# A hand-built stage order replaced by one list that mixes experts into attention

**Trace summary.** How to read it: one execution, slowest core, us unless ns; L and a number is a source line. 1 busy time by engine, 2 the same in 40 slices (tenths; PEclk the granted TensorE clock), 3 DMA queues, 4 the chain that set the end, 5 groups by cost and what they waited for, 6 DMA issues and landing times.

```text
span 176.3 us, 2380 instructions; the slowest of 8 cores (160.7 to 176.3 us)
## 1 busy us (share of the span) xinstructions
PE 135.1 (77%) x755; PEld 88.4 (50%) x755; DVE 95.3 (54%) x263; ACT 63.0 (36%) x123; POOL 89.9 (51%) x90
## 2 busy tenths in 40 slices
PE   5389296362765437939979499999999859999992
PEld 2156253251554215717735286666666536666640
DVE  0575988937699974788706042994233305222221
ACT  3055915822602557744324101232324211222211
POOL 8702500944994874925545370555522537555520
PEclk9999859855555555585899966999999999999999
DMA  5966642262600000000475524700199999970002
GB/s 139 258 192 175 159 128 83 80 137 44 243 1 2 4 1 5 0 0 13 56 155 137 137 99 130 242 0 0 10 70 141 140 157 156 152 197 0 0 4 60
DMA packets 11678, 16.33 MB, mean 93 GB/s; under 512 B 1130, under 2 KB 6250, under 8 KB 11538
## 3 DMA queue, kind: packets, MB, share of 16 engines
q1 hardware_dynamic: 11246, 15.40, 40.7%
q10 hardware_dynamic: 420, 0.79, 1.6%
HBM read 14.73 MB, written 1.38 MB: 91 GB/s over the span
## 4 chain that ended last, share of the span: by engine, by line
PE 46%; DVE 20%; DMA 14%; issue 11%; POOL 4%; ACT 3%; SPq 0%; DVEq 0%; POOLq 0%; ACTq 0%
PE bank L434 13%; PE bank L450 6%; PE bank L451 6%; PE bank L452 6%; DMA gate_b<-gate_scr 6%; DVE q_diag L842 5%; POOL gated_hid L983 4%; DMA ctx_s<-in_ctxT 4%; DMA q_diag<-maxT_s 3%; DVE row_max L861 3%; PE bank L507 2%; PE bank L524 2%; PE bank L472 2%; PE bank L466 2%; DVE neg_max L867 2%
## 5 line engine op out<-in xcount | busy, mean ns | idle before, releaser
L983 POOL TENSOR_TENSOR gated_hid<-probs_h,gate_b 128x512 f32<-128x512 f32 x32 | 40.6, 1278 | 41.6 <-DMA gate_b<-gate_scr 25.7
L908 DVE TENSOR_TENSOR probs_h<-probs_l,bank 128x512 f32<-128x512 f32 x32 | 22.0, 688 | 49.5 <-PE bank L452 31.7
L450 PE MATMUL bank<-x_h,w_h 128*128 128x512 f32 x68 | 41.8, 614 | 0.1
L434 PE MATMUL bank<-gated_hid,w_s 128*128 128x512 f32 x68 | 35.6, 613 | 6.2 <-POOL gated_hid L983 6.2
L682 ACT ACTIVATE probs_l<-bank 128x512 f32<-128x512 f32 x34 | 20.2, 595 | 54.6 <-DVE probs_h L908 33.2
L451 PE MATMUL bank<-x_h,w_l 128*128 128x512 f32 x68 | 28.4, 418 | 0.0
L452 PE MATMUL bank<-x_l,w_h 128*128 128x512 f32 x68 | 28.2, 415 | 0.0
L434 PEld LDWEIGHTS bank<-gated_hid,w_s 128*128 128x128 f32 x68 | 12.7, 192 | 12.2 <-POOL gated_hid L983 8.4
L967 POOL TENSOR_TENSOR probs_l<-probs,probs_h 128x512 f16<-128x512 f32 x16 | 18.5, 1176 | 0.4 <-ACT probs_h L654 0.3
L450 PEld LDWEIGHTS bank<-x_h,w_h 128*128 128x128 f32 x68 | 13.9, 204 | 9.3 <-DVE probs_h L908 4.3
L451 PEld LDWEIGHTS bank<-x_h,w_l 128*128 128x128 f32 x68 | 13.8, 203 | 8.9 <-issue 7.5
(11 more groups left out here) (110 smaller groups left out, 191.3 us busy)
## 6 DMA issues: line engine op xcount, KB each, us to landing
gate_b<-gate_scr SPq DMA_DIRECT2D x4, 1024.0 KB, 20.6
gate_b<-gate_scr SPq DMA_DIRECT2D x2, 1280.0 KB, 27.9
w_s<-in_w2T SPq DMA_DIRECT2D x1, 1088.0 KB, 6.3
gate_b<-gate_scr SPq DMA_DIRECT2D x2, 512.0 KB, 10.3
gate_b<-in_w1T SPq DMA_DIRECT2D x2, 320.0 KB, 5.7
gate_b<-in_w3T SPq DMA_DIRECT2D x2, 320.0 KB, 7.0
x_s<-in_x SPq DMA_DIRECT2D x2, 256.0 KB, 5.9
gate_b<-gate_scr SPq DMA_DIRECT2D x2, 256.0 KB, 6.9
```

The costliest lines, as they stand in the source:

```text
L434: pe.matmul(bank[Y[c]][:, 0:CH], w2_s[:, w, :], gated_hid[f % GATED][:, :], start=(s == 0), stop=(s == STEPS - 1)).then_inc(w2_mm, 1)
L450: pe.matmul(dst[:, :], hi[:, w, :], x2_h[:, at], start=True, stop=False)
L908: dve.tensor_tensor(dst[:, :], silu[f % 2][:, :], bank[H3[f % 2]][:, :], ALU.mult).then_inc(f_hid, 1)
L983: pool.tensor_tensor(gated_hid[f % GATED][:, :], hid[f % 2][:, :], gate_b[:, e, :], ALU.mult).then_inc(f_gated, 1)
```

**Timings so far.**

| what | measured |
|---|---|
| median of 3 runs | 176.94 us (176.49 to 178.5) |
| the profiled execution | 178.09 us; span of its slowest core 176.3 us |
| TensorE busy, mean clock of that core | 135.1 us, 0.826 |
| VectorE, GpSimd, ScalarE busy | 95.3, 89.9, 63.0 us |
| granted clock, 40 to 70 us | 0.50 |
| granted clock, 110 to 170 us | 1.00 |
| first st of quarter four starts (line 524) | 68.71 us |
| last pv (line 545) ends | about 82.5 us |
| one ACT_TABLE_LOAD | 1.28 us |

**Computes.**

```python
# x, ctx: (128, 64, 128); 16 heads of 8; mask all ones
x = x + tanh(g_xattn) * xattn(layernorm(x), ctx, ctx, mask)   # softmax over 64 keys
h = layernorm(x).reshape(-1, 128)
logits = h @ gate_w.T                       # 16 experts
_, sel = top_k(logits + expert_bias, 4)
g = scatter(softmax(logits[sel]))           # 0 for experts that are not chosen
routed = sum(g[:, e] * (silu(h @ w1[e].T) * (h @ w3[e].T)) @ w2[e].T for e in range(16))
shared = (silu(h @ sw1.T) * (h @ sw3.T)) @ sw2.T
out = x + tanh(g_ffn) * (shared + routed)
```

**Modification.** The helper `attend` and the table are gone, and `schedule()` returns a list. The step "ffn" falls into "up1" (first up projection and silu), "up3" (second up projection, product and gating) and "down"; each has its own place in the list. Steps of the first 17 experts stand between attention steps of quarters three and four. The up projections take three PSUM banks in turn in the first half and four in the second; silu and hid get buffers of their own instead of the memory of the probabilities. The hand-placed load of ScalarE's silu table is gone, so silu and exp alternate as the list has them. The output of the first half comes at the end.

```diff
+ORDER = [
...
+    ("ln2_stats", 0), ("ln2_stats", 1), ("ln2_scale", 0), ("w_rest", 1), ("ln2_scale", 1), ("x2T", 0),
+    ("x2T", 1), ("x2_rest", 0), ("v_sum", 2), ("x2_rest", 1), ("logits", 0), ("diag", 2), ("diag", 3),
+    ("up1", 0), ("router", 0, 0), ("up1", 1), ("router", 0, 1), ("router", 0, 2), ("scores", 8), ("scores", 9),
+    ("router", 0, 3), ("router", 0, 4), ("router", 0, 5), ("gexp", 0), ("w_high", 2), ("router", 0, 7),
+    ("up3", 0), ("w_rest", 2), ("w_high", 3), ("max", 8), ("max", 9), ("w_rest", 3), ("gateT", 0),
+    ("v_split", 2), ("max", 10), ("max", 11), ("up3", 1), ("scores", 10), ("scores", 11), ("scores", 12),
+    ("scores", 13), ("up1", 2), ("neg", 2), ("up1", 3), ("maxT", 2), ("max", 12), ("scores", 14), ("max", 13),
+    ("scores", 15), ("max", 14), ("down", 0), ("st", 8), ("max", 15), ("st", 9), ("neg", 3), ("st", 10),
+    ("up3", 2), ("maxT", 3), ("st", 11), ("norm", 4), ("up3", 3), ("pv", 8), ("pv", 9), ("up1", 4), ("st", 12),
+    ("st", 13), ("down", 1), ("down", 2), ("pv", 10), ("pv", 11), ("norm", 5), ("st", 14), ("st", 15),
+    ("ln2_stats", 2), ("up3", 4), ("down", 3), ("pv", 12), ("norm", 6), ("norm", 7), ("up3", 5), ("pv", 13),
+    ("up1", 5), ("up1", 6), ("pv", 14), ("pv", 15), ("ln2_scale", 2), ("ln2_stats", 3), ("up3", 6), ("up3", 7),
...
+    ("up1", 31), ("up3", 31), ("up3", 32), ("up1", 32), ("up1", 33), ("y", 0), ("up3", 33), ("down", 25),
+    ("down", 26), ("down", 27), ("down", 28), ("down", 29), ("down", 30), ("down", 31), ("down", 32),
+    ("down", 33), ("out", 0), ("y", 1), ("out", 1),
+]
...
-        silu, hid = ([m[:, 2 * i:2 * i + 2, :].rearrange("p r n -> p (r n)").bitcast(F32) for i in range(2)]
-                          for m in (probs_l, probs_h))
+        silu, hid = ([sb(f"{n}{i}", [128, CH]) for i in range(2)] for n in ("silu", "hid"))
...
+        H_RINGS = ((0, 1, 2), (0, 1, 2, 4))
+        ST_BANKS = ((0, 1), (6, 5))
...
+        def h_bank(f, which):
+
+            c, s = divmod(f, STEPS)
+            return H_RINGS[c][(2 * s + which) % len(H_RINGS[c])]
...
-                if step == "ffn":
-                    s, = more
-                    f = STEPS * n + s
...
+                if step == "up1":
+                    up(n, 0)
+                if step == "up3":
+                    up(n, 1)
+                if step == "down":
+                    down(n)
```

More of the change, by code:

```diff
@@ L41 @@
 GATED = 5
+LAG = 3
+GEXP_SILU = (False, True)
 GATE_GROUPS = ((0, 1), (1, 3), (3, 7), (7, 11), (11, EXPERTS))
@@ L56 @@
           "ids": EXPERTS, "gateT": EXPERTS, "wq": DIM, "wk": DIM, "bq": 1, "bk": 1}
[L59 to L88, removed]
@@ L91, in schedule @@
-def schedule():
[L93 to L119, removed]
@@ new lines @@
+ORDER = [
+    ("ln1_stats", 0), ("ln1_scale", 0), ("k_fast", 0), ("ln1_stats", 1), ("xT", 0), ("q_fast", 0),
+    ("k_slow", 1), ("k_slow", 2), ("diag", 0), ("q_slow", 1), ("scores", 0), ("w_high", 0), ("q_rest", 1),
+    ("k_rest", 1), ("scores", 1), ("w_rest", 0), ("max", 0), ("scores", 2), ("w_high", 1), ("max", 1),
+    ("scores", 3), ("max", 2), ("v", 0), ("max", 3), ("v", 1), ("small", 0), ("neg", 0), ("maxT", 0),
+    ("v_sum", 0), ("q_stack", 1), ("ln1_scale", 1), ("k_stack", 1), ("v_split", 0), ("v_sum", 1), ("xT", 1),
+    ("diag", 1), ("st", 0), ("st", 1), ("scores", 4), ("k_rest", 2), ("scores", 5), ("max", 4), ("scores", 6),
+    ("max", 5), ("scores", 7), ("max", 6), ("st", 2), ("max", 7), ("pv", 0), ("pv", 1), ("neg", 1),
+    ("maxT", 1), ("v_split", 1), ("q_slow", 2), ("st", 3), ("pv", 2), ("q_rest", 2), ("st", 4), ("k_stack", 2),
[3 rows of a table added]
+    ("x2T", 1), ("x2_rest", 0), ("v_sum", 2), ("x2_rest", 1), ("logits", 0), ("diag", 2), ("diag", 3),
[5 more added lines that the diff above has]
+    ("scores", 15), ("max", 14), ("down", 0), ("st", 8), ("max", 15), ("st", 9), ("neg", 3), ("st", 10),
[5 rows of a table added]
+    ("x2T", 3), ("down", 6), ("up1", 9), ("x2_rest", 3), ("logits", 1), ("down", 7), ("router", 1, 0),
+    ("router", 1, 1), ("router", 1, 2), ("router", 1, 3), ("router", 1, 4), ("up3", 9), ("up3", 10),
+    ("up1", 10), ("down", 8), ("router", 1, 5), ("router", 1, 6), ("router", 1, 7), ("up3", 11), ("up1", 11),
[8 rows of a table added]
+    ("down", 26), ("down", 27), ("down", 28), ("down", 29), ("down", 30), ("down", 31), ("down", 32),
+    ("down", 33), ("out", 0), ("y", 1), ("out", 1),
+]
@@ L122, in after @@
+def schedule():
+    return ORDER
 def after(eng, sem, count):
@@ L216, in build, with st_bank @@
         bank = [ctx.enter_context(nc.psum_tensor(f"bank{i}", [128, 512], F32)) for i in range(8)]
-        H1, H3, Y, O, W, M = (0, 1), (2, 4), (3, 5), 4, (5, 6), 7
+        Y, O, W, M = (3, 5), 4, (5, 6), 7
+        H_RINGS = ((0, 1, 2), (0, 1, 2, 4))
+        ST_BANKS = ((0, 1), (6, 5))
         K_BANKS = (0, 1, 2, 3)
         Q_BANKS = (4, 5, 6, 0)
+        QUERY_BANK = 2
         KEY_BANKS = (None, 7, 4)
-        V_BANKS = (3, 2, 2)
-        X2_BANKS = (2, 7, 5, 6)
-        OUT_BANKS = (6, 7)
+        V_BANKS = (3, 2, 6)
+        X2_BANKS = (2, 7, 7, 7)
+        OUT_BANKS = ((3, 6), (7, 0))
         def out_bank(t):
-            return Y[0] if t % 2 else O
+            return Y[0] if t % 2 and t < CHUNKS[0][1] * QTILES else O
+        def st_bank(n):
+            return ST_BANKS[n >= 2 * CHUNKS[0][1] * QTILES][n % 2]
+        def h_bank(f, which):
+            c, s = divmod(f, STEPS)
+            return H_RINGS[c][(2 * s + which) % len(H_RINGS[c])]
         d_pack_a, d_pack_b, d_mask, d_mask_scr, d_mask_k = (
@@ L261, in build, with router_links @@
         LAST = STEPS * len(CHUNKS) - 1
-        ROUTER, ROUTER_EXP = 13, 11
+        ROUTER_EXP = 11
+        def router_links(c):
+            return sum(16 if GEXP_SILU[i] else 13 for i in range(c))
         def tiles(part):
@@ L297, in gated_ready @@
                 eng.wait_ge(f_gated, gated(f + 1))
[L299 to L304, removed]
         def gated(f):
@@ L435, in down @@
                           stop=(s == STEPS - 1)).then_inc(w2_mm, 1)
-            taken = []
             def up(f, which):
@@ L442, in up @@
                 at = cols(CHUNKS[c])
+                pe.wait_ge(x2_lo, CHUNKS[c][1])
+                if c == 0 and w in [a for a, _ in PIECES]:
+                    pe.wait_ge(w_lo, 2 * [a for a, _ in PIECES].index(w) + 1 + which)
                 if which == 0:
[L444 to L447, removed]
+                    dst, hi, lo, done = take(h_bank(f, 0), f_silu, f + 1), w1_h, w1_l, h1_mm
                 else:
-                    dst, hi, lo, done = take(H3[f % 2], f_hid, f + 1), w3_h, w3_l, h3_mm
+                    dst, hi, lo, done = take(h_bank(f, 1), f_hid, f + 1), w3_h, w3_l, h3_mm
                 pe.matmul(dst[:, :], hi[:, w, :], x2_h[:, at], start=True, stop=False)
@@ L482, in _ @@
                     pe.wait_ge(xT_c, chunk_of(PROJ[n][0]) + 1)
-                    pe.matmul(take(H3[0], q_lo, n)[:, 0:width(PROJ[n])], wq, xnT[:, cols(PROJ[n])],
+                    pe.matmul(take(QUERY_BANK, q_lo, n)[:, 0:width(PROJ[n])], wq, xnT[:, cols(PROJ[n])],
                               start=True, stop=True).then_inc(q_mm, 1)
@@ L489, in _ @@
                 if step == "v":
+                    pe.wait_ge(d_ctx[n], 16)
                     dst = take(V_BANKS[n], v_sum, n + 1)
@@ L518, in _ @@
                     pe.wait_ge(d_max[t // QTILES], 16)
-                    dst = take(H1[n % 2], p_exp, n + 1)
+                    dst = take(st_bank(n), p_exp, n + 1)
                     for gg in range(2):
@@ L555, in _ @@
                     pe.wait_ge(c_gate, 2)
-                    logits = take(M, r_chain, ROUTER * n + 1)
+                    logits = take(M, r_chain, router_links(n) + 1)
                     for i, t in enumerate(tiles(CHUNKS[n])):
@@ L569, in _ @@
                     last.then_inc(g_t, 1)
-                if step == "ffn":
-                    s, = more
-                    f = STEPS * n + s
[L575 to L586, removed]
+                if step == "up1":
[4 more added lines that the diff above has]
+                    down(n)
                 if step == "out":
-                    for half, i in enumerate(OUT_BANKS):
+                    for half, i in enumerate(OUT_BANKS[n]):
                         pe.wait_ge(y_c, 2 * n + half + 1)
@@ L637, in _ @@
                     mm, i, hi, bias, done = (
-                        (q_mm, H3[0], q_h, bq, q_hi) if step == "q_slow" else (k_mm, KEY_BANKS[n], k_h, bk, k_hi))
+                        (q_mm, QUERY_BANK, q_h, bq, q_hi) if step == "q_slow" else (k_mm, KEY_BANKS[n], k_h, bk, k_hi))
                     act.wait_ge(mm, n)
@@ L651, in _ @@
                     after(act, p_lo, n + 1 - RING)
-                    act.activation(prob[n % RING][:, :], bank[H1[n % 2]][:, :], ACT.Exp, scale=SCALE)
+                    act.activation(prob[n % RING][:, :], bank[st_bank(n)][:, :], ACT.Exp, scale=SCALE)
                     after(act, pv_mm, n + 1 - RING)
```

(65 more changed lines are left out.)

**Forecast.** It took TensorE, at 2.26 us per expert step, and the gate broadcast after the router as bounds. Maxima arriving near 107 us, plus 28 + 43 + 10 + 6 + 4 us, gave 198 us, range 185 to 207.

**Effect.** Change in run time: +8.2%.

The changed kernel takes 193.22 us (median of 4 runs, 190.54 to 193.84), against 176.72 us for the kernel before beside it. The ratio is 1.082, with a 95% interval of 1.066 to 1.099: slower. In some executions the cores of one die are slowed; ratios are taken from the executions without that, medians from all, so the two can differ a little. The profiled execution took 193.84 us, and its slowest core spans 192.0 us.

The account below looks back on a forecast made before the run.

Parts of the forecast that it names:

- The main cause: SyncE's list order: quarter three's maxima are issued behind 4,096 KB of gate_b; slower by over 1% had chance 0.83.
- Queue first in, first out: SyncE's queue: gate_b pieces land one after another, the last 27.9 us after its issue, so maxima behind them wait.
- The first missed term: Router brought forward: first gate_b transfer issued near 78 us instead of 82.26 us.
- The second missed term: Hold on SyncE's queue: gate_b issued near 78 us, quarter three's maxima behind it arriving near 107 us.
- The sum from the arrival on: TensorE's work and tail after the maxima arrive near 107 us: 28 + 43 + 10 + 6 + 4 us, ending at 198 us.
- the second spread and the half clock: After the arrival: some 6 us for the second spread of maxima and for the half clock after idling.
- The other way the time could have ended: Spreads not held behind gate_b: attention ends near 90 us, no gate stall, about 164 us; faster by over 1%: 0.14.

**Why the prediction of a slowdown was right, and which terms were off.**

**The main cause.** The prediction said that a small transfer would be held behind a large one, and this is what happened. The new list puts the gate transpose of the first half ahead of the maxima of attention quarters three and four. SyncE issues transfers in list order, so the 16 KB that carry quarter three's maxima to the score matmuls stand behind 4,096 KB of broadcast gates. In the changed kernel the maxima are issued at 71.97 us and their reader starts at 101.05 us; TensorE sits idle for 28.6 us, and from 80 to 100 us no engine computes. With SyncE's order alone changed, so that the five broadcasts follow the two small transfers on the same queue, the idle time is 0.69 us and the kernel takes 174.92 us, against 193.22 us: a ratio to the kernel before of 1.005 (1.000 to 1.011) in place of 1.082. With three of the five broadcasts (1,792 KB) left in front, the idle time is 7.92 us and the kernel takes 173.31 us. The hold grows with the bytes ahead. The queue alone is not all of it: with the two small transfers issued by ScalarE, on another queue, while the broadcasts run, the idle time is still 16.19 us and the kernel takes 182.42 us.

**Queue first in, first out.** The prediction read this from the landings of the kernel before, where five broadcasts issued together landed one after another up to 27.9 us (the median over both halves; 28.7 us in the first). It held: the transfer records of the changed kernel show the first packet of the maxima at 99.9 us, when 2,013 of the 2,048 broadcast packets had started; the last broadcast landed at 101.0 us, 31.4 us after its issue. The Trainium skill, in "DMA: Bandwidth & Descriptors", section "Queues, rings and completion order", says that on each DMA engine the descriptors of one issuing queue are consumed in ring order; the trace agrees.

**When the hold begins and ends: two terms missed, and they partly cancelled.** The prediction put the first broadcast near 78 us, TensorE idle from about 85 us and the arrival of the maxima near 107 us. Measured: 66.50, 72.4 and 101.05 us.

The first missed term is how much earlier the router finishes: some 4 us were forecast and 15.8 us measured. Most of it lies before the router. VectorE's layer norm statistics of the second quarter, which the router needs, began 14.4 us earlier (VectorE's timeline, before and after):

```profile
50.61 4.79 DVE L842 TENSOR_SCALAR q_diag<-q_stack,pack_b_s 98x1024 f16<-98x1024 f16 x4
...
64.02 0.47 DVE L706 BATCH_NORM_STATS2 st<-x 128x6 f32<-128x128 f32 x2
```

```profile
49.59 0.48 DVE L680 BATCH_NORM_STATS2 st<-x 128x6 f32<-128x128 f32 x2
```

Four pieces of attention stood ahead of these statistics on VectorE in the kernel before and stand behind them now: q_diag (2.17 us) and maxima (5.1 us) of quarter three, and q_diag (4.79 us) and maxima (4.4 us) of quarter four, 16.5 us in all. (Both q_diag, 3.48 us together, now stand between the statistics and the router.) The prediction named only quarter three's, and took less than even their 7.3 us. No run moved these steps one by one, so how far each counts stays open.

The second missed term is the length of the hold. From the first broadcast to the arrival 29 us were forecast and 34.6 us measured. The forecast put 27.9 us, the time of the last broadcast from its own issue, behind the first broadcast's issue; in the kernel before the last of the five was issued 3.7 us after the first and landed 28.7 us later, 32.4 us together. So the hold began 11.5 us early, lasted 5.6 us longer, and ended 6 us early: the forecast was closer than its terms were, and that part of it is luck.

A smaller part of the earlier router is that VectorE's small steps became shorter. From the first step on the logits to the transfer of the gates to DRAM it took 9.05 us before and 7.29 us after. The first scaling of quarter two's maxima took 1.10 us before, and the conversion of the chosen experts' numbers in the router 1.19 us (VectorE's timeline of the kernel before):

```profile
33.22 1.10 DVE L867 TENSOR_SCALAR neg_max<-row_max 128x32 f16<-128x32 f32 x1
...
73.36 1.19 DVE L758 CAST top_at<-top_at 128x32 f32<-128x32 uint32 x1
```

and after:

```profile
36.29 0.18 DVE L842 TENSOR_SCALAR neg_max<-row_max 128x32 f16<-128x32 f32 x1
...
59.34 0.18 DVE L732 CAST top_at<-top_at 128x32 f32<-128x32 uint32 x1
```

**The sum from the arrival on: right in its total, close in its terms.** It had 28 us of down projections, 43 us of half up projections, 10 us for attention and router, 6 us for the second spread and the half clock, and 4 us of tail, 91 us in all. Measured from 101.05 us to the end of the span at 192.0 us: 91.0 us. TensorE's records split it into 28.8 us for 33 down projections, 46.5 us for 62 half up projections (the first of them while the granted clock was 0.62, from 100 to 110 us), 9.4 us of other matmuls, 3.4 us idle and 2.9 us behind its last matmul. What was left to do at the arrival was as forecast too: TensorE had made six half up projections and one down projection before it stood idle. So the miss of 5 us (198 forecast, 193.2 measured) is the arrival, which came 6 us earlier than forecast.

**The other way the time could have ended.** The prediction named about 164 us for a kernel whose small transfers aren't held and whose experts never stall for gates. With the first half's broadcasts cut to 256 KB (the gates of 15 of the 16 experts are left out) the changed kernel takes 165.49 us: 27.7 us less, and less than the kernel before. The mixed list is therefore not slow by itself, though silu and exp alternate in it and the ScalarE timeline shows six table loads of 1.28 us more than before. But the 164 us needs both conditions. With the maxima sent first and all gates behind them, the gates come late instead: GpSimd sits 13.3 us before its first multiplication by them, TensorE waits 8.2 us for GpSimd, and the time is 174.92 us, that of the kernel before beside it (ratio 1.005). The kernel before, with its first half's broadcasts cut to 256 KB too, takes 172.5 us against 165.5 us, so the change is worth about 4% once these broadcasts are out of its way.

**What to carry to other kernels.**

When steps move in a list that every engine follows, read the list once more for the queue that issues the transfers: a small transfer that everything waits for must not come to stand behind a large one, and the price of getting this wrong is the time of the bytes still ahead, here 28.6 us of idle time for 16 KB. A second queue is only half a remedy while the large transfer runs; the order on one queue, or cutting the large transfer so that its first pieces go before the small one and the rest behind, did more (182.4 us against 174.9 and 173.3 us). And when an overlap is planned, look for what fills the path instead: with the maxima first, the gates set the time, and the gain of the change (165.5 us without most of the first half's broadcasts) stayed out of reach.

**What the runs showed of the hardware that I had not expected.**

- A queue of its own doesn't free a small transfer from a large one. Issued by ScalarE at 69.35 us while the 4,096 KB of gates were broadcast from SyncE's queue, 64 packets of 256 bytes started at 78.8 us and were drawn out to 86.7 us; with nothing beside them, in the kernel before, they took 0.5 us and began 1.2 us after the issue. The Trainium skill, in "DMA: Bandwidth & Descriptors", section "Issuing engines are not separate DMA queues", says that transfers of all issuing engines run on the same 16 DMA engines and interleave. The drawn-out 8 us agree with it; what held the first packet for 9.4 us was not tried and stays open.
- Two kinds of small VectorE steps, a scaling and a conversion of 128x32 numbers, took six times as long while GpSimd worked: 1.10 and 1.19 us against 0.18 us each for the same forms. GpSimd was busy in both long cases (its probs_l subtractions ran from 32.02 us for 4.49 us, and another from 73.35 us for 1.16 us) and idle in both short ones. The longest, the same scaling in the changed kernel at 67.32 us, took 2.22 us, and GpSimd was at weight subtractions until 68.40 us. The Trainium skill, in "GPSIMD Engine Reference", section "Specifications", says that GpSimd shares its SBUF interfaces with VectorE and contends with VectorE instructions in a 2-port perf mode or with two SBUF inputs. The long steps beside GpSimd's work fit that; no run here separated the two engines to prove it, and none shows in which mode the steps ran.
